# Expert weights in ten 512 KB pieces through three other buffers, a conversion moved to ScalarE, and all tasks in other positions

## The edit

The expert weights go through three buffers of 512 KB (two halves of coef_b and x1) in ten pieces, where two 1 MB pieces went through probs and six of 512 KB through coef_b. GpSimd makes the low parts of all of them; VectorE keeps only the shared expert's. The waits on the low parts move from the attention to the experts of batch 0. The second bf16 part of q and k is made by ScalarE instead of VectorE, and `rest` has a buffer for each of the two. The long fill is 36 matmuls instead of 62. The five small loads (wd_sb among them, 1 MB) come ahead of the fourth stack load instead of the second. All positions of the tables are new.

```diff
--- before
+++ after
@@ constants @@
-SPLIT_BY_DVE = 3
-CHUNKS = 9
+SPLIT_BY_DVE = 1
+CHUNKS = 11
@@ FIRST: attention of batch 0 @@
-    "q": (-55.073,),
-    "qsplit": (-51.205, -50.706,),
-    "k": (-49.975,),
-    "ksplit": (-49.204, -48.08,),
-    "v": (-47.955,),
-    "mx": (-46.373, ... -26.377,),
-    "st": (-40.985, ... -20.184,),
-    "pv": (-36.159, -29.859, -24.782, -19.372,),
-    "oproj": (-16.777,),
-    "x1T": (-14.64,),
-    "router": (-13.977,),
-    "tk": (-13.742, ... -4.561,),
-    "coefT": (-2.11,),
+    "q": (-41.79744,),
+    "qsplit": (-39.05575, -35.58011,),
+    "k": (-38.45948,),
+    "ksplit": (-34.58562, -34.34461,),
+    "v": (-34.94957,),
+    "mx": (-30.17844, ... -10.15497,),
+    "st": (-18.91377, ... -5.20499,),
+    "pv": (-14.48416, -11.80229, -9.12266, -4.73055,),
+    "oproj": (-4.09896,),
+    "x1T": (-2.75554,),
+    "router": (-2.48295,),
+    "tk": (-2.45822, ... 0.06131,),
+    "coefT": (0.28541,),
@@ SECOND: attention of batch 1 (33 is added to each) @@
-    "mx": (-59.143, ... -24.34,),
-    "st": (-52.255, ... -15.087,),
-    "pv": (-44.902, -32.83, -21.468, -13.176,),
+    "mx": (-37.28825, ... -16.90544,),
+    "st": (-29.7532, ... -10.00651,),
+    "pv": (-25.07492, -19.11922, -15.04153, -9.3914,),
@@ EXPERTS_FIRST: experts of batch 0 @@
-    "g": (-3.109, 0.214, 1.961, ... 32.209,),
+    "g": (-0.83057, 0.52206, 1.587, ... 31.75085,),
@@ THIRD, STEADY, EXPERTS_SECOND, EXPERTS, EXPERTS_LAST: the same kinds, all at other positions @@
...
@@ WEIGHTS @@
-    "wld": (-56.531, -56.384, -47.421, -46.872, -42.585, -41.341, -40.132, -39.275, -25.529,),
-    "chunk": (-49.604, -47.209, -45.46, -44.958, -41.133, -40.296, -35.179, -34.642, -24.091,),
+    "wld": (-54.90554, -49.50968, -30.62557, -28.8309, -26.50037, -25.84849, -22.13895, -19.79817, -18.61871,
+        -13.76563, -12.36731,),
+    "chunk": (-33.77583, -23.64788, -20.57594, -19.93095, -19.73949, -19.49152, -18.46149, -17.97769, -13.60673,
+        -11.83078, -11.45542,),
@@ -364,7 +399,7 @@
 FILL = dict(mx=1, st=1, tk=1)
-FILL_BEFORE, FILL_START = 8, 62
+FILL_BEFORE, FILL_START = 8, 36
 BANK_SM = ("q", "k", "v", "mx", "mT")
 BANK_O = ("pv", "ot", "attT", "oproj", "x1T", "router", "coefT", "finT")
@@ -438,7 +473,7 @@
         xT_sb = sb("xT_sb", [P, S])
         qk_parts = sb("qk_parts", [P, 2, PARTS, S], BF16)
-        rest = sb("rest", [P, S])
+        rest = sb("rest", [P, 2, S])
         q_stack = sb("q_stack", [STACK, RING, S], BF16)
         k_stack = sb("k_stack", [STACK, RING, S], BF16)
         v_sb = sb("v_sb", [P, 2, NT, VPAD])
@@ -492,6 +527,7 @@
         sm_full, sm_free = sem("sm_full"), sem("sm_free")
         ob_full, ob_free = sem("ob_full"), sem("ob_free")
         part1_done = sem("part1_done")
+        part2_done = sem("part2_done")
         parts_done = sem("parts_done")
         parts_stored = sem("parts_stored")
         stacked = [sem(f"stacked{j}") for j in range(RING_PAIRS)]
@@ -526,17 +562,19 @@
-        wide, narrow = E * I // 2, E * I // 4
-        waiting = probs[:, :, :].rearrange("p h c -> p (h c)")
+        narrow = E * I // 4
         coef_flat = coef_b[:, :, :, :].rearrange("p a j t -> p (a j t)")
-        chunks = [(SWgu, sgu_hi[:, :], sgu_lo[:, :], hid[:, 0, 0:2 * P], 0),
-                  (Wg[:, 0:wide], wg_hi[:, 0:wide], wg_lo[:, 0:wide], waiting[:, 0:wide], 1),
-                  (Wu[:, 0:wide], wu_hi[:, 0:wide], wu_lo[:, 0:wide], waiting[:, wide:2 * wide], 2)]
-        for src, hi, lo, parts in ((Wg, wg_hi, wg_lo, (2, 3)), (Wu, wu_hi, wu_lo, (2, 3)), (Wd, wd_hi, wd_lo, (0, 1))):
-            for part in parts:
-                cols, half = slice(part * narrow, (part + 1) * narrow), part % 2
-                chunks.append((src[:, cols], hi[:, cols], lo[:, cols],
-                               coef_flat[:, half * narrow:(half + 1) * narrow], 3 + half))
+        places = [coef_flat[:, 0:narrow], coef_flat[:, narrow:2 * narrow], x1[:, :, :, :].rearrange("p a t d -> p (a t d)")]
+        chunks = [(SWgu, sgu_hi[:, :], sgu_lo[:, :], hid[:, 0, 0:2 * P], 0)]
+        for (src, hi, lo, part), place in zip(
+                ((Wg, wg_hi, wg_lo, 0), (Wu, wu_hi, wu_lo, 0), (Wd, wd_hi, wd_lo, 0),
+                 (Wg, wg_hi, wg_lo, 1), (Wu, wu_hi, wu_lo, 1), (Wg, wg_hi, wg_lo, 2), (Wu, wu_hi, wu_lo, 2),
+                 (Wd, wd_hi, wd_lo, 1), (Wg, wg_hi, wg_lo, 3), (Wu, wu_hi, wu_lo, 3)),
+                (0, 1, 2, 0, 1, 2, 0, 1, 0, 1)):
+            cols = slice(part * narrow, (part + 1) * narrow)
+            chunks.append((src[:, cols], hi[:, cols], lo[:, cols], places[place], 1 + place))
+        last_in_x1 = max(j for j, c in enumerate(chunks) if c[4] == 3)
+        gate_chunk, up_chunk, down_chunk = (1, 4, 6, 9), (2, 5, 7, 10), (3, 8)
         assert len(chunks) == CHUNKS
         small = [(wo_sb, woT), (rw_sb, rwT), (bias_sb, bias.unsqueeze(0).to_broadcast([P, E])),
@@ -617,9 +655,9 @@
                     par = n % 2
                     if kind == "wld":
                         place = chunks[i][4]
-                        if i - 2 >= SPLIT_BY_DVE:
-
-                            sp.wait_ge(lo_done, i - 2 - SPLIT_BY_DVE + 1)
+                        before = [j for j in range(i) if chunks[j][4] == place]
+                        if before:
+                            sp.wait_ge(lo_done, before[-1])
                         sp.dma_start(chunks[i][3], chunks[i][0]).then_inc(split_in[place], 16)
                     if kind == "ld":
@@ -638,7 +676,7 @@
                     if kind == "q" and n == 0:
                         sp.dma_start(id_sb[:, :], ident).then_inc(id_in, 16)
                         sp.dma_start(hid[:, 1, :], causal).then_inc(id_in, 16)
-                    if kind == "rs" and (n, i) == (0, 1):
+                    if kind == "rs" and (n, i) == (0, 3):
                         for dst, src in small:
                             sp.dma_start(dst[:, :], src).then_inc(w_in, 16)
                     if kind in ("q", "k"):
@@ -680,6 +718,8 @@
                             sp.dma_start(coef_dram[par].rearrange("e (k t q) -> t e k q", t=2, q=P)[t],
                                          coef_T[t * E:(t + 1) * E, :].rearrange("e (k q) -> e k q", q=P))\
                                 .then_inc(coef_stored, 16)
+                    if kind == "c" and (n, i) == (0, 0):
+                        sp.wait_ge(lo_done, CHUNKS - 1)
                     if kind == "c":
                         after(sp, seg, coef_stored, ("coefT",), ("coefT", n, 0), 16 * 2)
@@ -730,8 +770,14 @@
                         pe.wait_ge(wq_in, 16)
                     if kind == "k" and n == 0:
                         pe.wait_ge(wkv_in, 16 * 2)
-                    if kind == "pv" and (n, i) == (0, 0):
+                    if kind == "oproj" and n == 0:
                         pe.wait_ge(w_in, 16 * len(small))
+                    if kind == "g" and (n, i) == (0, SHARED):
+                        pe.wait_ge(waiting_free, SPLIT_BY_DVE)
+                    if n == 0 and i % 8 == 1 and kind in ("g", "u"):
+                        pe.wait_ge(lo_done, (gate_chunk if kind == "g" else up_chunk)[i // 8])
+                    if n == 0 and i % 16 == 1 and kind == "d":
+                        pe.wait_ge(lo_done, down_chunk[i // 16])
                     if kind == "mx" and (n, i) == (0, 0):
                         pe.wait_ge(const_done, CONSTS)
                         pe.wait_ge(zero_done, 2)
@@ -864,12 +910,13 @@
                         after(act, seg, parts_stored, ("q", "k"), ("k", n - 1, 0), 16 * PARTS)
                         act.activation(qk_parts[:, kind == "k", 0, :], sm_of(seg, task)[:, :], ACT.Copy)\
                             .then_inc(part1_done, 1)
+                    if kind in ("qsplit", "ksplit") and i == 0:
+                        side = int(kind == "ksplit")
+                        after(act, seg, sm_free, BANK_SM, (kind[0], n, 0))
+                        act.activation(qk_parts[:, side, 1, :], rest[:, side, :], ACT.Copy).then_inc(part2_done, 1)
                     if kind == "st":
                         h, part = divmod(i, 3)
                         after(act, seg, st_full, ("st",), task)
-                        if (n, i) == (0, 0):
-
-                            act.wait_ge(waiting_free, SPLIT_BY_DVE)
                         if part == 0 and h % HG == 0:
                             before = ("pv", n, h // HG - 1) if h else ("pv", n - 1, GROUPS - 1)
@@ -1109,18 +1156,14 @@
                     if kind in ("q", "k"):
                         after(dve, seg, part1_done, ("q", "k"), task)
-                        bank_free(dve, seg, parts_done, ("q", "k"), task)
-                        dve.tensor_tensor(rest[:, :], sm_of(seg, task)[:, :], qk_parts[:, kind == "k", 0, :],
-                                          ALU.subtract).then_inc(sm_free, 1)
-                    if kind in ("qsplit", "ksplit"):
-                        parts = qk_parts[:, kind == "ksplit"]
```

(172 more changed lines are left out.)

## The computation

```python
x = layernorm(x + attention(x))           # 16 heads, causal softmax, output projection
scores = sigmoid(x @ router_w.T)          # (tokens, 64)
coef = top8_of_4_groups(scores + e_bias)  # weights scaled to sum 2.5
g = einsum('th,ehi->tei', x, Wg); u = einsum('th,ehi->tei', x, Wu)
h = silu(g) * u * coef[:, :, None]
moe = einsum('tei,eih->th', h, Wd) + (silu(x @ SWg) * (x @ SWu)) @ SWd
out = layernorm(x + moe)
```

## Where the time went without the edit

| what | value |
|---|---|
| time, median of 3 runs | 962.25 us (961.48 to 963.02) |
| profiled execution, its own time | 962.95 us |
| its span | 961.2 us |
| PE busy | 940.5 us (98%) |
| DVE / ACT / POOL busy | 752.1 / 468.0 / 597.8 us |
| filler matmuls | 244, the last at 121.2 us |
| mean granted TensorE clock | 0.993 of full |
| share of PE in the chain that ended last | 85% |

### One profiled run, no edit

How to read it: one execution, slowest core, us unless ns; L and a number is a source line. 1 busy time by engine, 2 the same in 40 slices (tenths; PEclk the granted TensorE clock), 3 DMA queues, 4 the chain that set the end, 5 groups by cost and what they waited for, 6 DMA issues and landing times.

```text
span 961.2 us, 16058 instructions
## 1 busy us (share of the span) xinstructions
PE 940.5 (98%) x5012; PEld 574.7 (60%) x5012; DVE 752.1 (78%) x2374; ACT 468.0 (49%) x866; POOL 597.8 (62%) x651
## 2 busy tenths in 40 slices
PE   9899999999999999999999999999999999999996
PEld 4355466666666666666666656666666655666663
DVE  4776877799877997789967997789877997478655
ACT  2355445455555545555455545555455555543221
POOL 2343147765777757776766757776676767775653
PEclk9799999999999999999999999999999999999999
DMA  8551144432643253423633345323634223242431
GB/s 287 171 160 62 49 158 138 135 107 87 205 133 116 91 182 114 135 78 114 214 125 101 105 159 160 111 81 97 211 112 124 93 103 113 88 144 77 160 109 55
DMA packets 64340, 121.70 MB, mean 127 GB/s; under 512 B 6656, under 2 KB 36224, under 8 KB 63744
## 3 DMA queue, kind: packets, MB, share of 16 engines
q1 hardware_dynamic: 64256, 120.67, 39.1%
HBM read 98.37 MB, written 22.02 MB: 125 GB/s over the span
## 4 chain that ended last, share of the span: by engine, by line
PE 85%; DVE 7%; DMA 3%; issue 2%; POOL 1%; ACT 1%; SPq 0%; POOLq 0%; DVEq 0%
PE acc L844 12%; PE ob L785 7%; PE sm L755 7%; PE st L773 7%; PE pg L714 6%; PE pu L714 6%; PE pg L716 5%; PE pg L715 5%; PE pu L716 5%; PE pu L715 5%; PE acc L710 4%; PE acc L829 3%; PE acc L831 2%; PE acc L830 2%; PE ob L797 2%
## 5 line engine op out<-in xcount | busy, mean ns | idle before, releaser
L958 POOL TENSOR_TENSOR hid<-hid,coef_b 128x512 f32<-128x512 f32 x240 | 309.4, 1291 | 158.5 <-DVE hid L1215 99.6
L1147 DVE CUSTOM_DVE_ANT_0 max_out<-sm,causal_sb 128x128 bf16<-128x128 f32 (+3 forms) x512 | 236.0, 485 | 58.0 <-PE sm L755 54.0
L907 ACT ACTIVATE hid<-pg 128x512 f32<-128x512 f32 x243 | 145.4, 598 | 209.7 <-PE pg L716 203.4
L879 ACT ACTIVATE probs<-st 128x512 f32<-128x512 f32 (+1 forms) x384 | 194.5, 525 | 93.6 <-PE st L773 90.3
L1206 DVE SCALAR_TENSOR_TENSOR hid<-hid,pg 128x512 f32<-128x512 f32 x243 | 165.3, 680 | 54.4 <-ACT hid L907 53.2
L1215 DVE TENSOR_TENSOR hid<-hid,pu 128x512 f32<-128x512 f32 x235 | 160.3, 682 | 40.7 <-PE pu L716 37.9
L962 POOL TENSOR_TENSOR hid_lo<-hid,hid_hi 128x512 fp32r<-128x512 f32 x112 | 144.4, 1290 | 64.9 <-ACT hid_hi L914 64.3
L944 POOL TENSOR_SCALAR_AFFINE_SELECT probs<-probs 128x256 f32<-128x256 f32 x256 | 98.4, 410 | 61.5 <-ACT probs L879 61.5
L755 PE MATMUL sm<-k_stack,q_stack 72*128 72x128 bf16 (+3 forms) x512 | 132.5, 308 | 3.0 <-DMA k_stack<-k_rows_dram 2.4
L773 PE MATMUL st<-q_stack,k_stack 96*128 96x512 bf16 (+3 forms) x512 | 128.6, 304 | 0.1
L714 PE MATMUL pg<-x_hi,wg_hi 128*128 128x512 f32 x240 | 126.5, 527 | 1.3 <-DVE hid L1206 0.9
(11 more groups left out here) (161 smaller groups left out, 1295.5 us busy)
## 6 DMA issues: line engine op xcount, KB each, us to landing
coef_b<-coef_dram SPq DMA_DIRECT2D x128, 512.0 KB, 3.9
q_rows_dram<-qk_parts SPq DMA_DIRECT2D x24, 384.0 KB, 3.4
k_rows_dram<-qk_parts SPq DMA_DIRECT2D x24, 384.0 KB, 3.6
q_stack<-q_rows_dram SPq DMA_DIRECT2D x64, 144.0 KB
k_stack<-k_rows_dram SPq DMA_DIRECT2D x64, 144.0 KB
xT_sb<-in_xT SPq DMA_DIRECT2D x8, 256.0 KB, 3.9
y<-in_x SPq DMA_DIRECT2D x8, 256.0 KB, 4.2
out<-out_sb SPq DMA_DIRECT2D x8, 256.0 KB, 2.4
```

Of the source, the lines that this page charges most:

```text
L879: act.activation(probs[:, h % HG, at:at + wide], st_bank[i % 2][:, 0:wide], ACT.Exp, scale=C ** -0.5).then_inc(exp_done, 1)
L907: act.activation(hid_of(n, i), gate_bank(n, i)[:, :], ACT.Tanh, scale=0.5).then_inc(tanh_done, 1)
L958: pool.tensor_tensor(hid_of(n, i), hid_of(n, i), coef_b[:, half % 2, j, :], ALU.mult)\
L1147: last = dve.tensor_tensor_reduce(out=max_out[:, seg.nth(BANK_SM, task) % 2, col:col + wide], in0=sm_of(seg, task)[:, col:col + wide], in1 ...
```

## A guess before measuring

TensorE was taken as gapless from 150 us on, so the gain lay in the head: first routed expert 33 us earlier, about 15 us given back, leaving 18; clock even, 1 us off for friction, giving 945 us, range 931 to 957.

## Measured

New time over old: 0.9977, so close to no change.

The changed kernel takes 961.58 us (median of 20 runs, 957.38 to 963.59) against 963.09 us (20 runs) for the kernel before: ratio 0.9977, 95% interval 0.9967 to 0.9987. It is faster by 0.23%, some 2 us, where 17 were forecast (962.25 to 945 us).

The account below looks back on a forecast made before the run.

Parts of the forecast that it names:

- the gain was to come from the head: Head, before the first routed expert: that expert starts at about 94 us instead of 126.92, 33 us earlier.
- 159 of 244 fillers left, 18.5 us less: Head: new tables leave 159 of 244 filler matmuls, 18.5 us less; its worth depends on the idle time replacing them.
- First row maxima at about 17.5 us: Start of batch 0's attention: 26 fillers less and later weight loads bring the first row maxima from 22.1 to about 17.5 us.
- From there VectorE paces batch 0: maxima done at 50.5, output projection at 67.5 us: Batch 0's attention: VectorE needs some 33 us, the last group's remaining work adds 17; projection at 67.5 us, before at 96.67.
- Norm, router and routing in 20 to 22 us: Head after batch 0's output projection: this chain, nearly alone, takes 20 to 22 us instead of 24 with batch 1 interleaved.
- Clock counted as even: Head: easier DMA may return clock lost at 20 to 40 us (0.74), idle norm and routing may lower it; counted even.
- About 15 us of batch 1's attention given back: Beside the experts: 29 mx, 24 st, two pv and their transposes now follow there, about 15 us of TensorE.
- In the steady part another order is worth little, as TensorE has no gap: From 150 us on: TensorE has no gap, so another order of the same matmuls should be worth little.
- Strongest way to slower: gaps in the steady part: Steady part: new positions open 3 us gaps in each of seven batches; with a 15 us head gain, 968 us; slower 0.09.

## Review

### Why the prediction missed

**Main cause.** The head gained nothing by its shorter filler. With 85 filler matmuls less (18.5 us of TensorE), TensorE was idle for 17.6 us more in the first 125 us, and the gaps drew the granted clock down: low clock (1.2 of 2.4 GHz) for 34.1 us of the head instead of 10.2. At the shared expert of batch 3, with the same work done but for 0.5 us, the changed kernel is 7.9 us behind: 17.5 us more idle time ate all but 1 us of the 18.5 us, and TensorE's busy time less the fillers (at the 0.218 us of one at full clock) grew by 8.9 us, from 385.4 to 394.3, nearly all of it matmuls at the low clock. With fillers put into the gaps and the clock back, it was 384.4 us. What makes the kernel faster in the end, by 0.23%, is the steady part, which runs 1.74 us a batch and 3.2 us in the last one quicker, for the most part by its new order. That the forecast had the right sign is luck: the gain was to come from the head, which lost time, and came from the steady part, where little was expected.

Point by point:

- *159 of 244 fillers left, 18.5 us less.* The count was right. To book it as a gain, less idle time alone, was the error. When 80 of the remaining fillers were taken out as well (17.4 us), the time stayed at a ratio of 0.9976 (the changed kernel's is 0.9977) and the missing clock (length times one less the granted clock) rose by 16.7 us. There the fillers paid for themselves in clock. In the other direction, 86 fillers put into the idle gaps brought the low clock from 34.1 to 6.8 us and the ratio to 0.9940.
- *First row maxima at about 17.5 us.* They started at 20.22 us, and at 21.94 in another execution of the same head (that of the kernel in which only the steady positions were the old ones). In the kernel before, with its long fill alone cut from 62 to 36 matmuls, they stayed at 22.14 us after a wait of 4.98 us: the start is set by the stack's arrival, and that the change moved it at all is not shown.
- *From there VectorE paces batch 0: maxima done at 50.5, output projection at 67.5 us.* This is the step that failed most. The last transpose of maxima was at 78.45 us and the projection at 96.82, and in another execution of the same head at 94.13. The sum left out TensorE's own time for the chain: 48 row-maxima and 48 score tasks, 96 fillers between them and four pv, at half clock for long stretches, with a wait of 3.69 us for a stack in it. From the first row maxima to the projection TensorE was busy for 64.8 of 76.6 us, more than the 50 us forecast for the whole stretch. VectorE was busy for only 21.62 of the 40 us from 50 to 90, TensorE for 38.16. With the gaps filled the projection still came at 95.1 us, and with the stack loads issued first at 93.5, so neither the clock nor the stacks alone made the 29 us by which it was late.
- *Norm, router and routing in 20 to 22 us.* Right: from 96.82 to 117.44 us, 20.6. They end in an idle wait of 5.01 us and bring 10.2 us of low clock (3.4 from 100.9 us on, 6.8 from 117.9).
- *Clock counted as even.* Wrong by 12 us of missing clock. By estimate 8.4 us of that came out as longer matmuls (the 8.9 us above less 0.5 us of work), and the rest fell into idle time. Filling the gaps won back 14 us of missing clock, but only 3.5 us of time, as the 86 fillers (18.8 us) took more than the 12.0 us of idle time that went.
- *About 15 us of batch 1's attention given back.* The first routed expert came 7.7 us earlier (119.18 against 126.92), and at the shared expert of batch 3, when the task lists are level again, the lead of 7.7 us had become a lag of 7.9. That is 15.6 us, so the size held, though it includes the low clock after the routing and 0.5 us more work.
- *In the steady part another order is worth little, as TensorE has no gap.* Wrong: 218.91 against 215.43 us for two batches, with PE's records full in both. With only the positions new, a batch took 108.29 us; with only the positions old, 109.58, against 109.45 and 107.7. So a full busy share left 1.74 us a batch unseen. By the traces' lists of matmuls there are 268 changes between bf16 and fp32 matmuls in two batches before and 200 after, and the two kernels with exchanged steady positions have the count of the positions that they took over. That these changes of type are the cause was not isolated.
- *Strongest way to slower: gaps in the steady part.* None opened there in the changed kernel; they did when tables that don't belong together were joined (982.81 and 1006.88 us).

The Trainium skill, in "TensorE: Matmul & The Clock Gate", section "HAM oscillation — how this bites in real kernels", describes a kernel in which every wait for a DMA is followed by a cold start of TensorE. This trace agrees for the two long waits for a DMA: after the 3.77 us ahead of 20.22 us and the 3.69 us ahead of 44.62 us the clock is at half. In the other execution of the same head a wait of 2.78 us ahead of 44.34 us was followed by full clock.

What stays open: how the 64.8 us of TensorE and the 11.8 us of idle time between the first row maxima and the projection could be made shorter. Clock, stacks and mid-head fillers were varied one at a time and brought the projection 1.7 and 3.3 us forward and 0.8 us back, which is hardly more than the 2.7 us between two executions of the same head; the order of its tasks itself was not tried.

### What to carry to other kernels

Do not book removed filler matmuls as saved time: ask what clock the real work would have without them, and fill the waits that remain with no more than they are long. To forecast a chain that is laid bare, sum every engine's share of it, TensorE's at the clock it will get, and not only the engine that looks slowest. In a stretch where TensorE is always busy, compare the time of the same work (from batch to batch) and not the busy share; the tables of an order are made for one another, and half of them exchanged cost more than either whole (982.81 and 1006.88 us against 963.09 and 961.58). Before a shift of a few microseconds is read from one profile, look at how far two executions of the same part lie apart.

### What the runs showed of the hardware

The low clock came with sparse work too, not only after long gaps: without the fillers in the middle of the head the granted clock was 0.76 from 50 to 90 us, though no single wait of TensorE there was longer than 1.4 us, and with them it was 1.00. The granted clock of one and the same head differed from one execution to another: it was low for 34.1 us in one and for 20.5 us in the other. And the same matmuls, all back to back in the records, took 109.45 us a batch in one order and 107.7 us in another.
